# A new place for the work between score groups: sums in halves of the queries, moved feed-forward pieces, full-width last transposes

## What was changed

The table `SUMS` now holds pairs of a key tile and a range of queries: all 512, or the left or right 256 of them. Nine key tiles are given as two halves, in different places. The number of places that have sums goes from 24 to 23, and the order of the key tiles is no longer strictly ascending. The pieces of the feed-forward and the gate sigmoids move to earlier places, and in the places of `EARLY` a piece comes ahead of the sums. The last transpose of the hidden layer and the last matmul of the down product work on 128 features where 64 are in use; the other 64 are set to zero once, and VectorE takes both last tiles out in one copy.

```diff
--- before.py
+++ after.py
@@ -63,10 +63,14 @@
 
 
 
+LEFT, RIGHT, ALL = slice(0, BLK // 2), slice(BLK // 2, BLK), slice(0, BLK)
 SUMS = {
-    1: [0], 2: [1], 4: [2, 3], 6: [4], 8: [5, 6], 10: [7], 13: [8, 9], 16: [10, 11], 18: [12,
-    13], 20: [14], 21: [15], 22: [16], 25: [17, 18], 26: [19], 28: [20, 21], 30: [22], 32: [23,
-    24], 34: [25], 36: [26], 37: [27], 38: [28], 40: [29], 42: [30], 43: [31]
+    1: [(0, ALL)], 3: [(1, ALL), (2, ALL)], 4: [(3, ALL)], 7: [(4, ALL), (5, ALL)],
+    10: [(7, ALL)], 11: [(6, ALL)], 14: [(8, ALL)], 15: [(9, LEFT), (11, RIGHT)],
+    16: [(9, RIGHT), (10, ALL)], 18: [(11, LEFT)], 20: [(12, ALL), (13, RIGHT), (14, RIGHT)], 22: [(13, LEFT), (14, LEFT), (16, ALL)],
+    24: [(15, ALL)], 27: [(17, ALL), (18, ALL), (19, LEFT)], 29: [(20, ALL), (21, ALL)], 30: [(19, RIGHT)],
+    32: [(22, ALL), (23, ALL)], 35: [(26, ALL)], 37: [(24, ALL), (25, ALL), (27, LEFT)], 39: [(27, RIGHT), (29, LEFT)],
+    40: [(28, LEFT)], 41: [(28, RIGHT), (30, RIGHT)], 43: [(29, RIGHT), (30, LEFT), (31, ALL)]
 }
 
 
@@ -78,14 +82,19 @@
     return max(g for g in range(NGRP) if FIRST[g] <= n)
 
 
-assert [k for g in sorted(SUMS) for k in SUMS[g]] == list(range(KT))
-assert all(last_group(KEY * HG + HG - 1) <= g <= last_group(KEY * HG) + 5 for g in SUMS for KEY in SUMS[g])
+NSUM = sum(len(SUMS[g]) for g in SUMS)
+for KEY in range(KT):
+    COLS = [(g, q) for g in SUMS for k, q in SUMS[g] if k == KEY]
+    assert sorted(i for _, q in COLS for i in range(q.start, q.stop)) == list(range(BLK))
+    assert all(last_group(KEY * HG + HG - 1) <= g <= last_group(KEY * HG) + 5 for g, _ in COLS)
+assert SUMS[min(SUMS)][0] == (0, ALL) and SUMS[NGRP - 1][-1] == (KT - 1, ALL)
 FH = F // 2
 
 
-BEGIN = {7: "P", 19: "X", 23: "G0", 27: "G1", 31: "G2", 35: "G3"}
-END = {0: "H0", 3: "H1", 11: "D0", 15: "D1"}
-GATE_ACT = {25: 0, 29: 1}
+BEGIN = {5: "P", 17: "X", 19: "G0", 25: "G1", 31: "G2", 34: "G3"}
+END = {0: "H0", 1: "H1", 8: "D0", 12: "D1"}
+GATE_ACT = {22: 0, 27: 1}
+EARLY = (0, 8, 12, 17, 31, 34)
 PREP = {3 + 4 * i: i for i in range(9)}
 
 LAST_SIG, LAST_HI = 3, 4
@@ -269,7 +278,7 @@
         m_sg = carve(spent, 0, [F])
         m_tg = carve(spent, F, [F])
         m_hb = carve(spent, 2 * F, [F])
-        m_hq = carve(xh[:, :, :].rearrange("p t n -> p (t n)"), 0, [F])
+        m_hq = carve(xh[:, :, :].rearrange("p t n -> p (t n)"), 0, [(FT_FULL + 1) * P])
         m_hqT = carve(wqk[:, :, :].rearrange("p c n -> p (c n)"), 0, [FT_FULL + 1, P])
         m_xo = carve(wv[:, :, :].rearrange("p c n -> p (c n)"), 0, [2, D])
         m_lst = sb("m_lst", [P, 6])
@@ -941,8 +950,8 @@
                         dve.tensor_copy(m_hqT[:, 0:4, :].rearrange("p j n -> p (j n)"), ps[:, C_BANK, :])\
                            .then_inc(l_hT, 1)
                     else:
-                        dve.tensor_copy(m_hqT[:, 4, :], ps[:, C_BANK, 0:P])
-                        dve.tensor_copy(m_hqT[0:FR, 5, :], ps[0:FR, C_BANK, P:2 * P]).then_inc(l_hT, 1)
+                        dve.tensor_copy(m_hqT[:, 4:6, :].rearrange("p j n -> p (j n)"), ps[:, C_BANK, 0:2 * P])\
+                           .then_inc(l_hT, 1)
 
             def end_tile(k, par):
                 dve.wait_ge(l_D, k + 1)
@@ -981,12 +990,12 @@
                            .then_inc(l_ge, 1)
                 dve.wait_ge(l_ge, 4 * k + 4)
                 wait(dve, l_H, 2 * k)
-                to_grid(m_hq[:, :], m_hb[:, :], F, q_s[:, 0], q_xn[:, :], q_e[:, :], q_t[:, :]).then_inc(l_hq, 1)
+                to_grid(m_hq[:, 0:F], m_hb[:, :], F, q_s[:, 0], q_xn[:, :], q_e[:, :], q_t[:, :]).then_inc(l_hq, 1)
 
             def end_unit(u):
                 dve.wait_ge(b_gq, 16 * HG * (u + 1))
                 wait(dve, b_st, 16 * HG * u)
-                dve.wait_ge(b_pv, (u + 1) * KT)
+                dve.wait_ge(b_pv, (u + 1) * NSUM)
                 dve.tensor_tensor(fs[:, :], ps[:, SUM_BANK, :], gqb[:, :], ALU.mult).then_inc(b_ev, 1)
 
             def keep_weights(i):
@@ -1020,6 +1029,9 @@
                 if begins(j, g):
                     gates(u - HG)
                 if isinstance(j, int) and j == 0:
+                    if g == 1:
+                        dve.memset(m_hq[:, F:], 0.0)
+                        dve.memset(wdnT[FR:, FT_FULL, :], 0.0)
                     if g == 0:
                         keep_last()
                         dve.wait_ge(s_ffn, 16 * FFN_LOADS)
@@ -1267,13 +1279,13 @@
                                     qs[o:o + HROWS, par, h // 2, :], start=True, stop=True)
                 ins.then_inc(b_sc, 1)
 
-            def sums(kt, par, g):
+            def sums(kt, cols, par, g):
 
                 for h in range(HG):
                     n = kt * HG + h
                     q = max(i for i in range(NGRP) if FIRST[i] <= n)
-                    r = res[:, (NGRP // 2 * g + q // 2) % RES_CYCS, BANK[q % 2] + n - FIRST[q], :]
-                    ins = pe.matmul(ps[32 * h:32 * h + 32, SUM_BANK, :], vt[:, par, n * HD:n * HD + 32], r,
+                    r = res[:, (NGRP // 2 * g + q // 2) % RES_CYCS, BANK[q % 2] + n - FIRST[q], cols]
+                    ins = pe.matmul(ps[32 * h:32 * h + 32, SUM_BANK, cols], vt[:, par, n * HD:n * HD + 32], r,
                                     start=kt == 0, stop=kt == KT - 1, skip_group_check=True)
                 ins.then_inc(b_pv, 1)
 
@@ -1314,7 +1326,7 @@
                 elif what == "H1":
                     pe.wait_ge(l_hT, 2 * k + 1)
                     pe.transpose(c_ps[:, 0:P], m_hq[:, 4 * P:5 * P], idf[:, :])
-                    pe.transpose(ps[0:FR, C_BANK, P:2 * P], m_hq[:, 5 * P:F], idf[:, :]).then_inc(l_H, 1)
+                    pe.transpose(c_ps[:, P:2 * P], m_hq[:, 5 * P:6 * P], idf[:, :]).then_inc(l_H, 1)
                 else:
                     half = int(what[1])
                     if half == 0:
@@ -1322,8 +1334,7 @@
 
                         pe.wait_ge(l_r, k + 1 if isinstance(k, int) and k == NT - NTAIL - 1 else k + 2)
                     for j in range(3 * half, 3 * half + 3):
-                        w = P if j < FT_FULL else FR
-                        ins = pe.matmul(c_ps[:, 0:D], m_hqT[0:w, j, :], wdnT[0:w, j, :],
+                        ins = pe.matmul(c_ps[:, 0:D], m_hqT[:, j, :], wdnT[:, j, :],
                                         start=j == 0, stop=j == FT_FULL)
                     if half == 1:
                         ins.then_inc(l_D, 1)
@@ -1364,6 +1375,13 @@
                                                part[p][:, t, h * P:(h + 1) * P], idb[:, :])
                 ins.then_inc(a_last, 1)
 
+            def pieces(n, j, g):
+                u = HG * j + g
+                if n in END and ends(j, g):
+                    end_piece(END[n], u - HG - 1)
+                if n in BEGIN and begins(j, g):
+                    begin_piece(BEGIN[n], u - HG)
+
             def unit(j, g):
                 u, par = HG * j + g, g % 2
                 for n in range(NGRP):
@@ -1374,14 +1392,14 @@
                         if n + 2 == NGRP:
                             pe.wait_ge(b_in[1 - par], 16 * NIN * (2 * j + (g + 1) // 2 + 1))
                         scores(n + 2 - NGRP, 1 - par)
-                    for kt in sums_at(n):
+                    if n in EARLY:
+                        pieces(n, j, g)
+                    for kt, cols in sums_at(n):
                         if kt == 0:
                             pe.wait_ge(b_ev, u + 1)
-                        sums(kt, par, g)
-                    if n in END and ends(j, g):
-                        end_piece(END[n], u - HG - 1)
-                    if n in BEGIN and begins(j, g):
-                        begin_piece(BEGIN[n], u - HG)
+                        sums(kt, cols, par, g)
+                    if n not in EARLY:
+                        pieces(n, j, g)
                     if n in LAST and isinstance(u, int) and u == 0:
                         turn_last(list(LAST).index(n), LAST[n])
                     if n in PREP and isinstance(j, int) and j == 0 and g == 2:
```

## What the kernel has to compute

```python
x_norm = layernorm(x) * gamma + beta
q, k = l2_normalize(x_norm @ w_q), l2_normalize(x_norm @ w_k)    # per head
v = x @ w_v
resonance = 0.5 + 0.5 * tanh((q @ k.T - 0.27) * 15.0)            # T x T for each head, no softmax
gate_q = 0.25 + 0.75 * sigmoid(q . g_q); gate_k = 0.25 + 0.75 * sigmoid(k . g_k)
fused = (resonance * gate_q[:, None] * gate_k[None, :]) @ v
x = layernorm(x + fused @ w_o + b_o)
# feed-forward; fp4(a) puts blocks of 16 values on a grid of 8 magnitudes and back
h = silu(fp4(x) @ fp4(w_gate).T) * (fp4(x) @ fp4(w_up).T)        # 704 wide
out = layernorm(x + fp4(h) @ fp4(w_down).T)
```

## The kernel as it stood

| | before |
|---|---|
| median of 3 runs | 4317.87 us (4312.33 to 4320.58) |
| span of the profiled execution | 4317.8 us, no other time of it is given |
| TensorE matmuls (PE) busy | 4135.3 us, 96% |
| ScalarE (ACT) busy | 4003.5 us, 93% |
| VectorE (DVE) busy | 1561.2 us, 36% |
| chain that ended last | PE 71%, ACT 19%, DVE 4%, issue 3%, DMA 2% |
| granted TensorE clock | 9 tenths or more in 39 of 40 slices |
| the piece D0 (L1326) starts in two successive units at | 2041.52 and 2102.64 us |

### One profiled run, no edit

How to read it: one execution, slowest core, us unless ns; L and a number is a source line. 1 busy time by engine, 2 the same in 40 slices (tenths; PEclk the granted TensorE clock), 3 DMA queues, 4 the chain that set the end, 5 groups by cost and what they waited for, 6 DMA issues and landing times.

```text
span 4317.8 us, 69385 instructions
## 1 busy us (share of the span) xinstructions
PE 4135.3 (96%) x28776; PEld 1273.5 (29%) x28776; DVE 1561.2 (36%) x4540; ACT 4003.5 (93%) x3271; POOL 159.5 (4%) x120
## 2 busy tenths in 40 slices
PE   7988899999999999999999999999999999999997
PEld 5651222222222222222222222222222222222223
DVE  6764023333333333333333333333333333333336
ACT  4669999999999999999999999999999999999993
POOL 2330000000000000000000000000000000000001
PEclk9999999999999999999999999999999999999998
DMA  3454443444334543444344434553354334443450
GB/s 108 126 138 79 71 67 65 65 79 79 58 62 78 79 62 60 75 79 67 64 67 79 76 56 65 79 79 58 61 79 79 59 61 77 79 62 59 77 83 13
DMA packets 179871, 313.70 MB, mean 73 GB/s; under 512 B 65264, under 2 KB 141808, under 8 KB 154608
## 3 DMA queue, kind: packets, MB, share of 16 engines
q1 hardware_dynamic: 179568, 309.41, 42.5%
HBM read 266.82 MB, written 42.47 MB: 72 GB/s over the span
## 4 chain that ended last, share of the span: by engine, by line
PE 71%; ACT 19%; DVE 4%; issue 3%; DMA 2%; SPq 1%; POOL 0%; DVEq 0%; POOLq 0%; ACTq 0%
PE ps L1276 35%; PE ps L1266 20%; ACT room L714 19%; PE ps L1303 8%; PE ps L1326 4%; PE ps L1288 1%; DMA m_f<-fused_t 1%; DVE room L866 1%; PE ps L1294 1%; PE ps L1221 0%; DVE st L820 0%; SPq L539 0%; DVE xnT L856 0%; SPq L515 0%; PE ps L1232 0%
## 5 line engine op out<-in xcount | busy, mean ns | idle before, releaser
L714 ACT ACTIVATE room<-ps 128x1024 f32<-128x1024 f32 (+1 forms) x2816 | 3755.6, 1416 | 127.3 <-PE ps L1266 116.4
L1276 PE MATMUL ps<-room,vt 128*32 128x512 f32 x16384 | 2077.8, 602 | 0.0
L1266 PE MATMUL ps<-qs,room 64*128 64x512 f16 x8198 | 1314.2, 383 | 114.3 <-ACT room L714 99.9
L1266 PEld LDWEIGHTS ps<-qs,room 64*128 64x128 f16 x8198 | 302.1, 93 | 1769.8 <-ACT room L714 1295.1
L1276 PEld LDWEIGHTS ps<-room,vt 128*32 128x32 f32 x16384 | 374.9, 108 | 868.7 <-issue 867.6
L1303 PE MATMUL ps<-wguT,m_xqT 128*128 128x352 f32 x960 | 348.2, 485 | 0.0
L975 DVE TENSOR_TENSOR vz<-ps,vz 128x352 f32<-128x352 f32 x120 | 63.0, 525 | 692.9 <-ACT vz L724 692.9
L980 DVE TENSOR_TENSOR vz<-ps,vz 128x352 f32<-128x352 f32 x120 | 63.0, 525 | 604.4 <-PE ps L1303 604.4
L1326 PE MATMUL ps<-wdnT,wqk 128*128 128x256 f32 x720 | 198.9, 404 | 0.6 <-DVE wqk L945 0.6
L1303 PEld LDWEIGHTS ps<-wguT,m_xqT 128*128 128x128 f32 x960 | 162.6, 189 | 105.2 <-issue 54.3
L608 POOL TENSOR_TENSOR m_x<-m_x,bo 128x256 f32<-128x256 f32 x60 | 43.9, 732 | 3812.3 <-DMA m_x<-in_L_attn_x_dram 3812.3
(11 more groups left out here) (172 smaller groups left out, 2233.6 us busy)
## 6 DMA issues: line engine op xcount, KB each, us to landing
room<-k_parts SPq DMA_DIRECT2D x520, 256.0 KB, 9.4
vt<-v_gated SPq DMA_DIRECT2D x65, 1024.0 KB, 17.8
qs<-q_parts SPq DMA_DIRECT2D x520, 32.0 KB, 10.3
gqb<-q_gates SPq DMA_DIRECT2D x256, 64.0 KB, 2.1
room<-in_L_attn_x_dram SPq DMA_DIRECT2D x16, 512.0 KB, 4.1
v_gated<-vz SPq DMA_DIRECT2D x64, 128.0 KB, 2.2
fused_t<-fs SPq DMA_DIRECT2D x256, 32.0 KB, 1.7
q_parts<-room SPq DMA_DIRECT2D x30, 256.0 KB, 2.5
```

The source lines that it names most:

```text
L714: act.activation(res[:, c, o:o + m, :], ps[:, o:o + m, :], ACT.Sigmoid, scale=2 * SHARP / QK_UP ** 2, bias=-2 * SHARP * THRESH).then_inc(b ...
L1266: ins = pe.matmul(ps[:, BANK[n % 2] + i, :], ks[o:o + HROWS, par, h // 2, kt * P:(kt + 1) * P], qs[o:o + HROWS, par, h // 2, :], start=Tru ...
L1276: ins = pe.matmul(ps[32 * h:32 * h + 32, SUM_BANK, :], vt[:, par, n * HD:n * HD + 32], r, start=kt == 0, stop=kt == KT - 1, skip_group_che ...
```

## On the chip

New time over old: 1.0043, so close to no change.

The changed kernel takes 4334.78 us (median, 4328.56 to 4342.89), the kernel before 4316.72 us (4312.33 to 4320.58): a ratio of 1.0043, 95% interval 1.0028 to 1.0059. It is slower. The profiled execution of the changed kernel has a span of 4326.8 us, 9.0 us above the span before; it is one of the quicker runs, so the trace shows about half of the difference of the medians.

The account below looks back on a forecast made before the run. The prediction took the main stage as bound by nearly equal TensorE and ScalarE (60.1 and 59.4 us per unit). Finer packing wins 43 us, less 5 us for P's wait: 4280 us, range 4230 to 4345 us.

Parts of the forecast that it names:

- The base of the sum: Main stage: TensorE has 60.1 us of work per 61.1 us unit, ScalarE 59.4; TensorE's idle time is 1.0 us.
- the share of two thirds: TensorE's 1.0 us idle per unit: two thirds go by finer packing, 0.7 us in some 62 units, 43 us.
- A half costs half: Sums on TensorE: a further key tile costs 0.86 us, so a half should cost 0.43 us.
- The strongest counter-argument: Sums: eight weight loads make a half 0.53 us, 18 halves add 1.8 us per unit; kernel about 4365 us.
- the 0.02 us extra for each: Sums on TensorE: an allowance for each of the 18 halves, 0.36 us in all.
- The full-width last transposes: Down product: D1 at full width takes D0's 1.49 us instead of 1.69, minus 0.20 us.
- the price of P's wait: P two places earlier: 11 of 49 late units wait 2 us longer, 0.4 us per unit on average; 5 us subtracted.
- slack would take up some: P's wait: some of the average 0.4 us per unit is taken up by slack, so only 5 us is subtracted.

## Afterwards

### Why the prediction was wrong: the moved piece waits for its load

**The main cause.** The piece P, the output projection of a finished tile, was moved two places earlier in a unit, and there its attention sums (m_f) are often not yet back from memory. In the changed kernel P asks for them 7.29 us after VectorE starts to take the unit's sums out of PSUM, where it asked after 9.57 us before, and they land 7.0 to 9.9 us after. P waited for this load in 38 of 60 units (10 of 60 before), 33.1 us in all (6.7 before), and each such wait stops the scores that ScalarE needs. With the same load issued ahead of the stores and the gate loads, and everything else of the change kept, the kernel took 4291.1 us instead of 4334.8; the kernel before with that same load order took 4312.1 instead of 4313.7. The wait thus costs the changed kernel about 43.7 us, or about 41 us when each is held against the kernel before of its own session (4316.7 and 4313.7 us), and the kernel before 1.6 us, within the noise. Without it the change makes the kernel 21 us faster; with it, 18 us slower. The kernels with the early load are a measurement and not a finished kernel: for the first tile of a block of queries (14 of the 60 tiles) the right sums are not all stored so early, and older ones are loaded. In the changed kernel P waited only 3.8 of its 33.1 us in those 14.

**The base of the sum was right, its gain too large.** It said that TensorE and ScalarE are nearly equal, that TensorE idles 1.0 us per unit, and that finer packing can win part of that. The undisturbed unit went from 61.12 us to 60.71 us, a gain of 0.41 us against 0.7 forecast, and without the wait the whole kernel gained 21 us against 43. No row stood behind the share of two thirds that the forecast took. Without any loss at P the forecast stood at 4275 us, 16 us under the 4291.1 measured with the load early (19 us if the two sessions are set equal); the rest of the 55 us by which the forecast missed is P's wait.

**A half costs half: right.** The strongest counter-argument was that a half key tile takes 0.53 us in place of 0.43. The chain of waits of the changed kernel between 2000 and 2130 us shows runs of sums of several lengths (start us, us, what; a whole key tile or a half are each x8):

```profile
2031.32 2.29 PE ps L1288 x24
...
2034.14 1.00 PE ps L1288 x16
...
2035.46 0.57 PE ps L1288 x8
```

The first is two whole tiles and a half, the second two halves, the last one half. Two halves take 1.00 us where a whole tile alone takes 0.99, and the single half takes 0.57, which is 0.43 behind an entry of 0.13 to 0.14 us. The 18 halves are free, although they bring 28% more matmul instructions in the sums; the 0.02 us extra for each that the sum had put down did not show either.

**The full-width last transposes: priced too high.** The sum took 0.20 us per unit off for D1, the second part of the down product, as its record shrinks from 1.69 to 1.49 us. It did shrink, but the scores behind it grew by as much: with that part alone added, and the load early in both kernels, the unit went from 61.12 to 61.11 us, and the time from 4312.1 to 4309.1 us, a step that the noise could make. Where matmuls overlap at their ends, a stretch is to be measured from the start of the one to the end of the next few.

**The step that failed is the price of P's wait.** The prediction named the right hazard and gave it 5 us; it cost 41 to 44 us. The step has two faults. First, it counted the 11 units of 49 that were already late as the only ones that would be later. But a list of waits tells how often the load lost the race against P at 9.57 us; it says nothing of how narrowly it won the rest. With 2.28 us less of time, the units that had won by less became late too: 38 of 60 in place of 10. The trace of the kernel before had this to read: 45 of its 60 loads landed later than 7.29 us, with a median of 7.96 us. Held against P at 7.29 us, these landings give an estimate of 64 us of waits, and held against 9.57 us they give 7 us, where 6.7 were measured. In the changed kernel the loads landed somewhat sooner (median 7.58 us) and the waits were 33.1 us. Second, even its own count gave 0.4 us per unit, some 25 us in all, and it took off only 5, because slack would take up some. No slack did: a P that waited 1.03 us, with the P before it in time, came 61.81 us behind that one instead of 60.71.

On the other schedule the same effect shows: with P alone moved two places earlier in the kernel before, it took 4380.3 us, 27 of 60 units waited, and the waits with what followed them were 0.42 us of its 1.10 us per unit; the other 0.69 us was P standing between places that have sums, which makes scores late.

**Behind the two longest waits TensorE's clock was lower.** Leaving out the first two P's, two waits of the changed kernel, of 2.14 and 2.56 us, were followed by a granted clock of 0.57 over the next 4 us, the level of 1.2 GHz for most of it in place of 2.4. The changed kernel in stretches (from:to, us, busy time of PE with count, granted clock, share of DMA, GB/s):

```profile
1860.00:1864.00 4.00, 1.86 (x14) 1.00 1.06 176
1864.00:1868.00 4.00, 4.00 (x21) 0.57 1.07 116
1868.00:1872.00 4.00, 3.84 (x28) 1.00 0.94 111
```

Two key tiles took 2.87 us there instead of 1.85, and after each of these two waits the following unit was 62.52 and 62.14 us long though P waited 0.25 us and not at all. That is 1.4 to 1.6 us each time, some 3 us in the whole: an addition to the wait, not the main term. The Trainium skill's page "TensorE: Matmul & The Clock Gate" (Part 1: The HAM clock gate) says that an idle TensorE is put back to 1.2 GHz and a busy one released to 2.4; the trace agrees. With the load early, both falls were gone along with the waits. The length of one wait does not decide it alone: with P moved alone, a wait of 1.76 us was followed by a granted clock of 0.65 and one of 2.16 us by the full clock, and in the changed kernel with the early load the clock was 0.57 from 576 to 580 us, behind idle times of 0.48, 0.28 and 1.38 us within 7 us.

**The first four units lost time too.** The first sums are taken out at 379.16 us before and 378.28 us after, the fourth at 558.99 and 565.26 us. The three units between, which do not yet have the pieces of a finished tile, thus cost 7.2 us more, and the forecast had put nothing on them. Of that, 3.1 us lie in the unit in which the weights are transposed, at places that were set for the old table; it is as long, 63.29 us against 60.16, in the changed kernel with the early load, at a full granted clock. A further 3.6 us lie in the next unit, where two idle stretches of 1.68 and 1.76 us stood on either side of a granted clock of 0.57, and the clock was low again (0.65 over 4 us) behind the second. That unit was 60.26 us long in the changed kernel with the early load, which has the same code in this unit, so this part comes and goes from run to run.

**The trace adds up.** In the profiled executions, 9.0 us = 4.9 us until the first P, plus 59 units at 0.10 us, less 1.9 us from the last P to the end. The medians differ by 18 us, so the other executions of the changed kernel lost more than the profiled one; where, no trace shows.

What stays open is how much of the 21 us is due to the halves and how much to the other new places; no run separated them. The full-width transposes have at most a small part in it.

### What to carry to other kernels

Before a consumer of a load is moved earlier, measure for many iterations how long after its trigger it starts and when the data land, and compare the new start with the whole spread; the waits of the old profile show only the loads that are already late. When two engines are nearly equal, as here, a late arrival is not made good by slack, so free the loads first and repack then: another order of issue was worth 41 to 44 us in the changed kernel and nothing clear of noise in the kernel before. For one tile in four that order can't be had as it was measured, since the data is stored only then. A table tuned for the steady units should also be checked on the first ones, which have other work in the same places.

### What the runs showed of the hardware

- Four column-tiled float32 matmuls of 256 columns cost half of those of 512, down to 0.43 us for a half key tile of 8 instructions, with no extra for the second set of weight loads.
- The granted clock fell to 0.57 over the 4 us behind idle times of 2.14 and 2.56 us inside a stage in which TensorE is otherwise mostly busy (95% over the kernel); behind waits for m_f of 1.70 and 1.83 us the granted clock stayed at 1.00. But in one of the first units a granted clock of 0.57 stood behind an idle time of 1.68 us, and with P moved alone one of 0.65 behind a wait of 1.76 us.
- A DMA from SyncE mostly took 0.32 to 0.46 us of issue; nine of them ahead of a load, four of them stores that it has to wait for, put it 4.9 to 6.4 us behind the start of the operation that triggers the first, more than the median 2.5 us that it needs to land. Issued ahead of the stores, the same load landed 3.3 to 4.8 us behind that start.
